# A graph attention and expert kernel: router logits from eight more columns, biases put in PSUM by ScalarE, other group sizes

## The chip, the cores and the metric

One core of a Trainium2 chip runs the whole program. The metric is the device time of one execution in microseconds (us); of several executions the median counts. SyncE (SP) issues most DMAs, TensorE (PE) multiplies, VectorE (DVE), ScalarE (ACT) and GpSimd (POOL) do the rest, each from its own queue in order, synchronised by semaphores.

## What is computed

6250 nodes of 256 features, 200000 edges sorted by receiver. A layer norm, a graph attention with 8 heads of 32 over the edges, an output projection and the residual; then a layer norm, a router that sends each node to two of eight experts, and the experts' two matrices with the residual. Cut from the reference:

```
qkv = layernorm(x) @ W_qkv.T + b_qkv
att = einsum('mhd,mhd->mh', Q[receivers], K[senders]) / sqrt(32)
out = segment_softmax_sum(att, V[senders], receivers)
x = x + out @ W_ff.T + b_ff
xn = (x - mu) * rsqrt(var + eps) * gamma + beta
logits = xn @ Wr + br;  top 2 of 8, softmax over the two
h = gelu(xn @ W1[e] + b1[e]);  y_e = h @ W2[e] + b2[e]
x = x + sum over the two experts of w_e * y_e
```

## The kernel before

The nodes are padded to 49 blocks of 128 rows. Four phases follow each other, each with one program per engine, and a barrier between them.

**Preparation** (`phase_prepare`). DVE normalises blocks of x in place; PE turns each block (`turn`, L529) and multiplies it with the transposed W_qkv (`project`, L539: 512 columns, then 256), ScalarE copies the turned block (L610), DVE adds the bias and puts q into `acc` and k, v into a tile that SP writes to DRAM (`biased`, L340 and L342). Beside it DVE and PE make the tables of the edges. `small_inputs` loads the router's and the experts' small vectors after block 7; nothing waits for them before the end of the phase.

**Attention** (`phase_attention`) gathers k and v of the senders over GpSimd's queue and leaves, per block, the weighted sum of v (256 columns) and the sum of weights (8 columns, `HEADS`) in `acc`, 264 columns a block (`W`).

**Node stage** (`phase_node`). One step per block n, each engine in the order of its own loop. DVE divides by the sums (`normalized`, L1190, giving `o`, two blocks ahead); PE turns it (`turn_outputs`, L1413), ScalarE copies it (`copy_outputs`, L1361), PE multiplies with W_ff and adds b_ff by a product of one row of ones with b_ff (`project`, L1422 and L1423) into one of two PSUM banks `yp`; DVE adds x (`node_rows`, L1198, semaphore y1) and takes the moments (L1202, L1206). SP writes the row out and loads x eight blocks ahead.

Blocks form groups (`SIZES`). After a group's last block ScalarE takes the root (`roots`, L1368), DVE the scales (`scales`), ScalarE writes normalised rows z (`rows`, L1378), two blocks a step (`ROW_PAIRS`); SP writes z to DRAM for the experts, PE turns z (`turn_rows`, L1442), ScalarE copies that (`copy_rows`, L1386) and PE multiplies it with the router's weights, scaled by gamma (`route`, L1456). When all of a group's logits are there, DVE's `gate` (L1253 to L1289), some 22 small operations that mostly wait for each other, finds the top two and each node's place in the list of its expert; in the middle it waits for PE's running counts (`positions`, L1464 and L1465). GpSimd then scatters node number and weight into the table of places, two indirect DMAs a block (L1161). At the end `map_places` and `fill_places` read the table back.

```
for n in range(END):
    for q in pairs_at(n, 3):
        turn_rows(q)
    if n < BLOCKS:
        project(n)
    if n + 1 < BLOCKS:
        turn_outputs(n + 1)
    ...
    for t in groups_at(n - 1, 3):
        positions(t)
    for q in pairs_at(n, 3):
        route(q)
```

That is PE's loop; the lags (`pairs_at`, `groups_at`) set at which step the z pairs of a group and its gate come, the gate three steps and half a group's size after the group's last block.

**Experts** (`phase_experts`). 56 pairs of 128 places are gathered from z, turned, scaled, multiplied with the weights of their expert (L1603, L1611) and added to the output. It begins when the places are known.

Of the kernel before, what the change touches and what calls it, by code (L numbers as in the profile page):

```python
# [76 lines left out]
ROW_PAIRS = [(t, i, tuple(range(FIRST_OF[t] + 2 * i, min(FIRST_OF[t] + 2 * i + 2, LAST_OF[t] + 1))))  # L77
             for t in range(len(SIZES)) for i in range(-(-SIZES[t] // 2))]
# [33 lines left out]
def phase_prepare(nc, core, d):  # L112
# [5 lines left out]
    with ExitStack() as st:  # L118
# [4 lines left out]
        wqkvT = sb("p_wqkvT", [P, KC, 3 * D], F32)  # L123
# [3 lines left out]
        mv = sb("p_mv", [P, 2, SB, 2], F32)  # L127
        std = sb("p_std", [P, 2, SB], F32)
# [47 lines left out]
        emptied = core.sem("p_emptied")  # L176
# [10 lines left out]
        names = ("stats", "mv", "std", "rstd", "xh", "tp", "xhT", "qkvp", "qkv")  # L187
# [15 lines left out]
        def ff_chunk(n):  # L203
            c, k = n // KC, n % KC
            return w_rows[:, 3 * KC + c, k * P:(k + 1) * P], core.wffT[:, k, c * P:(c + 1) * P]
# [4 lines left out]
        with nc.Block() as block:  # L210
# [20 lines left out]
            def _(sp):  # L231
# [22 lines left out]
                def small_inputs():  # L254
# [3 lines left out]
                    sp.dma_start(core.b_ff[:, :], d["b_ff"].unsqueeze(0)).then_inc(small_in, 16)  # L258
                    sp.dma_start(core.br[:, :], d["br"].partition_broadcast(P)).then_inc(small_in, 16)
                    sp.dma_start(core.wr[:, :, :], d["Wr"].rearrange("(k p) e -> p k e", p=P)).then_inc(small_in, 16)  # L260
                    sp.dma_start(core.b1_rows[:, :], d["b1"].rearrange("e (c p) -> (e c) p", p=P)
                                 ).then_inc(small_in, 16)
                    for k in range(KC):
                        for tile, name in ((core.gamma, "gamma"), (core.beta, "beta")):
                            sp.dma_start(tile[:, k:k + 1], d[name][k * P:(k + 1) * P].rearrange("(p a) -> p a", a=1)
                                         ).then_inc(small_in, 16)

                def row_table():
# [4 lines left out]
                             ).then_inc(x_in[0], 16)  # L273
                dst_first = d["edges"][:, P:P + 1]
# [6 lines left out]
                for n in range(BLOCKS):  # L281
                    sp.wait_ge(s["qkv"], n + 1)
                    sp.dma_start(d["kv_table"][n * P:(n + 1) * P, :], kv[:, n % SB, :]).then_inc(kv_out[n % SB], 16)
                    if n == 7:
                        small_inputs()
# [8 lines left out]
                sp.wait_ge(small_in, 16 * (5 + 2 * KC))  # L294
# [4 lines left out]
            def _(dve):  # L299
# [16 lines left out]
                def aggregate(t):  # L316
                    for j in range(SB):
                        dve.wait_ge(s["stats"], t * SB + j + 1)
                        if t >= 2:
                            dve.wait_ge(s["std"], t - 1)  # L320
                        dve.bn_aggr(mv[:, t % 2, j, :], stats[:, t % 2, j, :]).then_inc(s["mv"], 1)

                def invert(t):
                    dve.wait_ge(s["std"], t + 1)
                    dve.reciprocal(rstd[:, t % 2, :], std[:, t % 2, :]).then_inc(s["rstd"], 1)

                def normalize(t, js):
                    for j in js:
                        dve.wait_ge(s["rstd"], t + 1)
                        row = x_t[:, t % 3, j, :]  # L330
                        dve.tensor_scalar(row, row, mv[:, t % 2, j, 0:1], rstd[:, t % 2, j:j + 1], ALU.subtract,
                                          ALU.mult).then_inc(s["xh"], 1)

                def biased(n):
# [7 lines left out]
                    dve.tensor_tensor(kv[:, n % SB, :], qp[n % 2][:, D:3 * D], b_qkv[:, D:3 * D],  # L342
                                      ALU.add).then_inc(s["qkv"], 1)

# [11 lines left out]
                def group_sizes():  # L356
                    dve.wait_ge(cnt_ps, 1)
                    then(dve.tensor_scalar(T[:, :], sums_ps[:, 0:NB1], -1.0, 0.0, ALU.add, ALU.max))
# [115 lines left out]
                invert(0)  # L474
                normalize(0, range(SB))
                count_tiles()
                for n in range(BLOCKS):
# [17 lines left out]
                    if n == 5:  # L495
                        tiles_of_visits()
                    if n == 16:
# [24 lines left out]
            def _(pe):  # L522
# [10 lines left out]
                def project(n):  # L533
# [3 lines left out]
                    for lo, hi in ((0, 512), (512, 768)):  # L537
# [3 lines left out]
                    mm.then_inc(s["qkvp"], 1)  # L541

# [22 lines left out]
                pe.wait_ge(wt_used, WT)  # L565
                for n in range(BLOCKS):
# [3 lines left out]
                    if n == 0:  # L570
                        pe.wait_ge(step, 1)
                        pe.matmul(sums_ps[:, 0:NB1], core.ones[:, :], cnt[:, :], start=True, stop=True
                                  ).then_inc(cnt_ps, 1)
                    if 4 <= n < 4 + WTF:
# [11 lines left out]
            def _(act):  # L586
# [12 lines left out]
                def roots(t):  # L599
                    act.wait_ge(s["mv"], (t + 1) * SB)  # L600
                    if t >= 2:
                        act.wait_ge(s["rstd"], t - 1)
                    act.activation(std[:, t % 2, :], mv[:, t % 2, :, 1], ACT.Sqrt, bias=core.eps[:, :]
# [414 lines left out]
def phase_node(nc, core, d):  # L1018
# [3 lines left out]
    with ExitStack() as st:  # L1022
# [11 lines left out]
        zT = sb("n_zT", [P, 2, 2 * KC, P], F32)  # L1034
        eps2 = sb("n_eps2", [P, 1], F32)
        betas = sb("n_betas", [P, KC, P], F32)
        wr = sb("n_wr", [P, KC, EXPERTS], F32)
        br = sb("n_br", [P, EXPERTS], F32)
# [43 lines left out]
        z_tp = ps("n_z_tp", [P, 2 * KC, P], F32)  # L1082
        lp = [ps(f"n_lp{i}", [P, 512], F32) for i in range(2)]
        POS = 256
# [5 lines left out]
            "o", "o_tp", "oT", "yp", "y1", "stats", "mv", "std", "rstd", "shift", "z", "z_tp", "zT", "lg")}  # L1090
        iotas, made, turned_small, small_done, b1_copied = (core.sem("n_" + n) for n in (
            "iotas", "made", "turned_small", "small_done", "b1_copied"))
# [8 lines left out]
        def group_of(n):  # L1101
            return max(t for t in range(GROUPS_OF) if FIRST_OF[t] <= n)

        def pairs_at(step, lag):

            return [q for q, (t, i, _) in enumerate(ROW_PAIRS) if LAST_OF[t] + lag + i == step]

        def groups_at(step, lag):
# [595 lines left out]
```

## Time and profile before

| what | value |
|---|---|
| median of 3 runs | 3072.43 us (3066.48 to 3079.42) |
| the profiled execution | 3066.79 us, span 3065.0 us |
| busy, whole span | PE 2717.5, DVE 2306.2, POOL 2009.1, ACT 1956.0 us |
| mean granted clock of PE | 0.941 |

Engines are PE (products), PEld (its weight loads), DVE, ACT, POOL, SP; a name with q is the engine's queue of instructions that are not counted as busy. A product of 32-bit numbers stands as two records, so `x4` after L1422 is the two products of a block. A timeline row gives the start, the time until the last of its x instructions ends, the instruction (out<-in, shape), and in brackets the idle time before it with what ended it; a busy time by stretch gives for each engine the busy us with the number of instructions, then PE's granted clock (1.00 is 2.4 GHz, 0.50 is 1.2), the DMA engines' busy share and GB/s. A group row gives busy us and mean ns of one, then the idle time before them, by releaser.

### The profile page before, as it was taken

What the parts mean: (1) busy time and instruction counts of PE and PEld (TensorE: products, weight loads), DVE (VectorE), ACT (ScalarE), POOL (GpSimd) and SP (SyncE); (2) the same over time, 40 slices, a digit from 0 to 9 for tenths busy, and PEclk for the clock granted to TensorE, in tenths of its full rate; (3) what the DMA queues carried; (4) which work ended last, traced back from release to release, by engine and by line L of the source; (5) the groups of instructions that cost most, each with busy time, mean ns of one, the idle gap of its engine ahead of it and who ended that gap; (6) DMA issues with size and microseconds to landing.
All of it is one profiled execution on the core that took longest, in us unless ns stands there. A gap on an engine that the chain in (4) does not pass through costs nothing. (4 is left out here: it accounts for less than half of the span.)

```text
span 3065.0 us, 53539 instructions
## 1 busy us (share of the span) xinstructions
PE 2717.5 (89%) x12426; PEld 2075.5 (68%) x12426; DVE 2306.2 (75%) x5201; ACT 1956.0 (64%) x5986; POOL 2009.1 (66%) x2023
## 2 busy tenths in 40 slices
PE   8978899888989999999988999988977896599998
PEld 5546676666767667667766767666754564488887
DVE  7759999999999999999999999999973434233333
ACT  1158888888888888888888888888852222222222
POOL 2057777777777777777777777777750244477776
PEclk9989999999999999999999999999985755799999
DMA  5667777777777777777777777777781361444442
GB/s 175 146 181 214 212 212 213 214 212 213 214 211 214 212 214 212 213 213 213 212 213 214 213 214 213 211 212 214 213 145 33 88 126 49 118 67 68 66 67 38
DMA packets 240904, 529.19 MB, mean 173 GB/s; under 512 B 63523, under 2 KB 121622, under 8 KB 240375
## 3 DMA queue, kind: packets, MB, share of 16 engines
q0 software_dynamic: 158576, 464.36, 55.3%
q1 hardware_dynamic: 75383, 54.76, 7.3%
q10 hardware_dynamic: 6672, 6.95, 0.7%
q8 instruction: 109, 1.79, 0.2%
q14 instruction: 164, 1.34, 0.1%
HBM read 485.66 MB, written 43.90 MB: 173 GB/s over the span
## 5 line engine op out<-in xcount | busy, mean ns | idle before, releaser
L724 POOL DMA_INDIRECT a_kv_ring<-kv_table,a_meta x1664 | 1595.2, 959 | 619.4 <-issue 452.9
L871 PE MATMUL a_total<-a_kv_ring,a_onehot 128*128 128x264 f32 x3328 | 945.7, 408 | 161.7 <-DVE a_total L818 147.4
L855 PE MATMUL a_q_edge<-acc,a_onehotT 128*128 x3328 | 895.6, 392 | 37.9 <-DVE a_prod L740 22.9
L871 PEld LDWEIGHTS a_total<-a_kv_ring,a_onehot 128*128 128x128 f32 x3328 | 578.2, 194 | 286.4 <-DVE a_kv_ring L806 170.2
L855 PEld LDWEIGHTS a_q_edge<-acc,a_onehotT 128*128 128x128 f32 x3328 | 588.2, 191 | 237.6 <-issue 175.1
L740 DVE TENSOR_TENSOR a_prod<-a_q_edge,a_kv_ring 128x512 f32<-128x512 f32 x832 | 568.0, 683 | 184.4 <-DVE a_att L749 102.5
L942 ACT ACTIVATE a_onehot<-iota_bf,a_meta 128x128 f32<-128x128 bf16 x1664 | 576.1, 402 | 10.6 <-DMA a_meta<-meta_table 10.6
L806 DVE TENSOR_TENSOR a_kv_ring<-a_p,a_kv_ring 128x512 f32<-128x512 f32 x832 | 563.4, 678 | 18.0 <-ACT a_p L983 17.8
L961 ACT COPY acc<-a_total 128x264 f32 x832 | 314.7, 378 | 391.3 <-PE a_total L871 352.6
L749 DVE TENSOR_REDUCE a_att<-a_prod 128x16 f32<-128x512 f32 x832 | 558.3, 671 | 0.4
L952 ACT ACTIVATE a_onehot<-a_onehot,ones 128x256 f32<-128x256 f32 x832 | 434.2, 522 | 0.1
L963 ACT ACTIVATE a_total<-a_total,keep 128x264 f32<-128x264 f32 x831 | 385.7, 464 | 0.0
L926 ACT COPY a_onehotT<-a_tp 128x256 f32<-128x256 f32 x832 | 308.4, 371 | 36.4 <-PE a_tp L842 33.5
L842 PE MATMUL a_tp<-ident,a_onehot 128*128 128x128 f32 x1664 | 320.7, 275 | 3.2 <-ACT a_onehot L952 3.2
L842 PEld LDWEIGHTS a_tp<-ident,a_onehot 128*128 128x128 f32 x1664 | 236.2, 142 | 89.2 <-ACT a_onehot L952 4.1
L1626 ACT ACTIVATE e_hT<-e_hp,b 128x256 f32<-128x256 f32 x224 | 104.5, 473 | 267.6 <-PE e_hp L1603 267.3
L1161 POOL DMA_INDIRECT place_table<-g_record,g_place_i x98 | 94.8, 967 | 173.1 <-DVE g_place_i L1283 145.4
L1535 POOL DMA_INDIRECT out<-e_y,places x112 | 180.1, 1608 | 38.8 <-issue 32.9
L1603 PE MATMUL e_hp<-e_xnT,w 128*128 128x256 f32 x896 | 203.7, 381 | 0.0
L1611 PE MATMUL e_yp<-w,e_hT 128*128 128x256 f32 x896 | 202.5, 379 | 0.0
L1558 DVE TENSOR_SCALAR e_xnT<-e_tp,gamma,beta 128x256 f32<-128x256 f32 x112 | 55.7, 540 | 189.7 <-PE e_hp L1603 179.8
L1611 PEld LDWEIGHTS e_yp<-w,e_hT 128*128 128x128 f32 x896 | 170.6, 190 | 22.8
(264 smaller groups left out, 2375.0 us busy)
## 6 DMA issues: line engine op xcount, KB each, us to landing
a_kv_ring<-kv_table,a_meta POOLq DMA_INDIRECT x1664, 3.7
kv_table<-p_kv SPq DMA_DIRECT2D x49, 256.0 KB, 2.5
w<-in_W SPq DMA_DIRECT2D x16, 512.0 KB, 4.8
a_begins<-begins_table SPq DMA_DIRECT2D x104, 64.5 KB
n_x<-in_x SPq DMA_DIRECT2D x49, 128.0 KB, 2.8
out<-acc SPq DMA_DIRECT2D x49, 128.0 KB
z_table<-n_z SPq DMA_DIRECT2D x49, 128.0 KB, 4.7
p_x_t<-in_x ACTq DMA_DIRECT2D x6, 896.0 KB, 5.6
```

Of the source, the lines that this page charges most:

```text
L724: pool.indirect_dma_start(kv_ring[:, 2 * slot + u, :], None, d["kv_table"], bass.IndirectOffsetOnAxis(ap=meta[:, c, 2 * n + u:2 * n + u + ...
L740: dve.tensor_tensor(prod[:, n % 2, :].rearrange("p (u k) -> p u k", u=2), q_edge[slot % 3][:, :].rearrange("p (u k) -> p u k", u=2), kv_ri ...
L749: dve.tensor_reduce(att[:, c, n * 2 * HEADS:(n + 1) * 2 * HEADS], prod[:, n % 2, :].rearrange("p (g k) -> p g k", k=DH), X, ALU.add).then_ ...
L806: dve.tensor_tensor(v, p.unsqueeze(3).to_broadcast([P, 2, HEADS, DH]), v, ALU.mult).then_inc(pv_done, 1)
L842: mm = pe.transpose(tp[s % 2][:, u * P:(u + 1) * P], onehot[:, (c * STEPS + s) % RING_STEPS, u, :], core.ident[:, :])
L855: mm = pe.matmul(q_edge[(c * STEPS + s) % 3][:, u * D:(u + 1) * D], onehotT[:, s % 2, u, :], core.acc[:, bass.ds(blk * W + (W + HEADS), D) ...
L871: mm = pe.matmul(total[:, 0:W], onehot[:, slot, u, :], kv_ring[:, 2 * slot + u, D - HEADS:2 * D], start=False, stop=True, skip_group_check ...
L942: ins = act.activation(onehot[:, slot, u, :], core.iota_bf[:, :], ACT.Abs, scale=-1.0, bias=receiver[:, u:u + 1])
L952: act.activation(onehot[:, slot, :, :], onehot[:, slot, :, :], ACT.Relu, scale=-1.0, bias=core.ones[:, 0:1]).then_inc(onehot_done, 1)
L961: act.copy(core.acc[:, bass.ds(blk * W, W)], total[:, 0:W])
L963: act.activation(total[:, 0:W], total[:, 0:W], ACT.Copy, scale=core.keep[:, bass.ds(at(STEPS, n - LAG), 1)]).then_inc(kept, 1)
L1611: mm = pe.matmul(yp[half][:, 0:D], hT[:, c, half * P:(half + 1) * P], core.w2[:, e, c, :], start=(c == 0), stop=(c == HC - 1))
```

## The change

The router's logits no longer come from z. The output product gets eight more columns: W_ff times the gamma-scaled router weights, computed once in preparation (`router_products`), so that a block's product is 264 wide and its first eight columns are the attention's part of the raw logits. The part of x comes from eight more columns in the projection of preparation: x normalised times the same weights, rescaled by the standard deviation (`biased`, `x_logits`) and corrected for mean and b_ff (`x_parts`). DVE adds both (`node_rows`), and `gate` subtracts the mean times the column sums and multiplies with 1/std before it adds the bias. z is still made and written, but neither turned nor multiplied any more.

b_ff is no longer a product: ScalarE copies it, with eight zeros in front, into the PSUM bank of block n + 2 (`biases`) once y1 of block n is there, and `project` accumulates on it. For the first two blocks PE puts it there by a product with the identity.

The groups are 4, 4, 5, 6, 8, 11 and 11 blocks instead of nine of 3 to 7, a gate comes two steps after its group's last block, and the lists `ROW_PAIRS`, `pairs_at` and `groups_at` give way to `rows_at` and `gates_at`. In preparation the router's weights and gamma are loaded before the first edges, the other small inputs after block 4 instead of 7, and waited for at block 9.

```
-SIZES = (3, 4, 7, 7, 7, 7, 7, 4, 3)
+SIZES = (4, 4, 5, 6, 8, 11, 11)
...
 def biased(n):
...
+    dve.tensor_scalar(core.x_logits[:, n, :], qp[n % 2][:, 3 * D:3 * D + EXPERTS], std[:, n:n + 1], None,
+                      ALU.mult).then_inc(s["x_logits"], 1)
...
+def router_rows():
+    dve.wait_ge(router_in, 16 * (1 + KC))
+    for k in range(KC):
+        ins = dve.tensor_scalar(wqkvT[:, k, 3 * D:], wr_raw[:, k, :], core.gamma[:, k:k + 1], None, ALU.mult)
+    ins.then_inc(routed, 1)
...
+def x_parts(t):
+    lo, hi = t * SB, (t + 1) * SB
+    then(dve.tensor_tensor(bias_x[:, :, :], mv[:, lo:hi, 0].unsqueeze(2).to_broadcast([P, SB, EXPERTS]),
+                           core.wr_sums[:, :].unsqueeze(1).to_broadcast([P, SB, EXPERTS]), ALU.mult))
+    then(dve.tensor_tensor(bias_x[:, :, :], bias_x[:, :, :],
+                           moved[:, :].unsqueeze(1).to_broadcast([P, SB, EXPERTS]), ALU.add))
+    dve.wait_ge(s["x_logits"], hi)
+    then(dve.tensor_tensor(core.x_logits[:, lo:hi, :], core.x_logits[:, lo:hi, :], bias_x[:, :, :], ALU.add))
...
 def project(n):
...
-    for lo, hi in ((0, 512), (512, 768)):
+    for lo, hi in ((0, 512), (512, 3 * D + EXPERTS)):
...
+def router_products():
+    pe.wait_ge(spread_done, 1)
...
+    for k in range(KC):
+        pe.matmul(sums_ps[:, 64:72], core.ones[:, :], wqkvT[:, k, 3 * D:], start=(k == 0), stop=(k == KC - 1))
...
 def node_rows(n):
...
-    dve.tensor_tensor(y_at(n), yp[n % 2][:, 0:D], x_t[:, n % XSLOTS, :], ALU.add).then_inc(s["y1"], 1)
+    dve.tensor_tensor(raw_at(n, n + 1)[:, 0, :], yp[n % 2][:, 0:EXPERTS], core.x_logits[:, n, :], ALU.add)
+    dve.tensor_tensor(y_at(n), yp[n % 2][:, EXPERTS:W], x_t[:, n % XSLOTS, :], ALU.add
+                      ).then_inc(s["y1"], 1)
...
 def gate(t):
...
-    dve.wait_ge(s["lg"], hi)
-    dve.wait_ge(small_done, 1)
-    then(dve.tensor_tensor(logits[:, 0:g, :],
-                           lp[t % 2][:, 0:g * EXPERTS].rearrange("p (b e) -> p b e", e=EXPERTS),
-                           over_blocks(br[:, :]), ALU.add))
+    then(dve.tensor_tensor(key[:, 0:g, :], over_experts(mv[:, lo:hi, 0]), over_blocks(core.wr_sums[:, :]), ALU.mult))
+    then(dve.tensor_tensor(left[:, 0:g, :], raw_at(lo, hi), key[:, 0:g, :], ALU.subtract))
+    then(dve.tensor_tensor(key[:, 0:g, :], left[:, 0:g, :], over_experts(rstd[:, lo:hi]), ALU.mult))
+    then(dve.tensor_tensor(logits[:, 0:g, :], key[:, 0:g, :], over_blocks(core.br[:, :]), ALU.add))
...
+def biases(n):
+    act.wait_ge(s["y1"], n - 1)
+    act.copy(yp[n % 2][:, 0:W], core.b_ff[:, :]).then_inc(s["bias"], 1)
...
 def project(n):
...
-        pe.wait_ge(s["y1"], n - 1)
+        pe.wait_ge(s["bias"], n - 1)
     for k in range(KC):
-        pe.matmul(yp[n % 2][:, 0:D], oT[:, n % 3, k, :], core.wffT[:, k, :], start=(k == 0), stop=False)
-    pe.matmul(yp[n % 2][:, 0:D], core.ones[0:1, :], core.b_ff[:, :], start=False, stop=True
-              ).then_inc(s["yp"], 1)
+        mm = pe.matmul(yp[n % 2][:, 0:W], oT[:, n % 3, k, :], core.wffT[:, k, :], start=False,
+                       stop=(k == KC - 1), skip_group_check=True)
+    mm.then_inc(s["yp"], 1)
```

PE's queue in the node loop, from a block's z transposes to its router products (`n_z_tp` turned z, `n_yp` the output product, `n_o_tp` the turned attention output, `n_lp` the logits), before:

```order
L1442 MATMUL n_z_tp<-ident,n_z 128x128 x4
L1422 MATMUL n_yp<-wffT,n_oT 128x256 x2
L1423 MATMUL n_yp<-b_ff,ones 128x256
L1413 MATMUL n_o_tp<-ident,n_o 128x128 x2
L1456 MATMUL n_lp<-n_wr,n_zT 128x8 x4
```

And with the change, at a step where a gate's counts (`n_pos`) stand in the loop:

```order
L1465 MATMUL n_yp<-wffT,n_oT 128x264 x2
L1456 MATMUL n_o_tp<-ident,n_o 128x128 x2
L1473 MATMUL n_pos<-g_chosen,g_before 128x40
L1474 MATMUL n_pos<-g_upto,g_ones 128x40
L1465 MATMUL n_yp<-wffT,n_oT 128x264 x2
```

Every step is now one product of 264 columns and two transposes; only the six steps behind a gate hold two more products.

ScalarE's queue in the node loop around a group's root (`n_std`), before (`n_oT` the copied transposes, `n_z` normalised rows, `n_zT` copied z transposes):

```order
L1368 ACTIVATE n_std<-n_mv,n_eps 128x7
L1361 COPY n_oT<-n_o_tp 128x256 x2
L1378 ACTIVATE n_z<-acc,n_shift,n_rstd 128x256 x2
L1386 COPY n_zT<-n_z_tp 128x512
L1361 COPY n_oT<-n_o_tp 128x256
```

With the change:

```order
L1420 ACTIVATE n_std<-n_mv,n_eps 128x5
L1432 COPY n_yp<-b_ff 128x264
L1413 COPY n_oT<-n_o_tp 128x256
L1432 COPY n_yp<-b_ff 128x264
L1413 COPY n_oT<-n_o_tp 128x256
L1427 ACTIVATE n_z<-acc,n_shift,n_rstd 128x256 x2
L1432 COPY n_yp<-b_ff 128x264
```

The copy of the biases closes every step, behind the root and behind the z rows where there are any.

DVE's queue from the last block's row to the gate behind it, before:

```order
L1198 TENSOR_TENSOR acc<-n_yp,n_x 128x256
L1202 BN_STATS n_stats<-acc 128x6
L1206 BN_AGGR n_mv<-n_stats 128x2
L1253 TENSOR_TENSOR g_logits<-n_lp,n_br 128x56
L1258 TENSOR_REDUCE g_top<-g_logits 128x7
```

With the change:

```order
L1261 TENSOR_TENSOR acc<-n_yp,x_logits 128x8
L1262 TENSOR_TENSOR acc<-n_yp,n_x 128x256
L1267 BN_STATS n_stats<-acc 128x6
L1271 BN_AGGR n_mv<-n_stats 128x2
L1276 RECIPROCAL n_rstd<-n_std 128x11
L1279 SCALAR_TENSOR_TENSOR n_shift<-n_mv,n_rstd 128x11
L1305 TENSOR_TENSOR g_key<-n_mv,wr_sums 128x88
L1307 TENSOR_TENSOR g_left<-acc,g_key 128x88
L1308 TENSOR_TENSOR g_key<-g_left,n_rstd 128x88
L1309 TENSOR_TENSOR g_logits<-g_key,br 128x88
L1312 TENSOR_REDUCE g_top<-g_logits 128x11
```

Behind the last row one gate of eleven blocks is left instead of gates of seven, four and three.

## Rows read from the trace of the kernel before

**Rows 1.** The page's first line: span and instructions.
```profile
span 3065.0 us, 53539 instructions
```

**Rows 2.** Busy us by stretch: PE, PEld, DVE, ACT, POOL; granted clock, DMA share, GB/s.
```profile
168.00:2349.00 2181.00, 1940.19 (x9154) 1482.26 (x9154) 1929.56 (x4057) 1748.94 (x5512) 1595.22 (x1664) 0.98 0.72 205
...
2349.00:2631.00 282.00, 213.80 (x712) 138.37 (x712) 115.99 (x469) 63.38 (x140) 96.47 (x105) 0.58 0.35 81
```

**Rows 3.** Groups by line, node stage: busy, mean ns, idle before, releasers.
```profile
L1198 DVE TENSOR_TENSOR acc<-n_yp,n_x 128x256 f32<-128x256 f32 x49 | 20.8, 424 | 124.3 <-PE n_yp L1423 118.3 <-issue 2.8 <-DMA n_x<-in_x 2.7
```

**Rows 4.** Timeline, a bare step of the node loop: start us, us, instruction, idle before.
```profile
2360.60 2.07 PE L1422 MATMUL n_yp<-wffT,n_oT 128*128 128x256 f32 x4 [0.46 <-ACT n_oT L1361]
...
2362.61 1.22 PE L1423 MATMUL n_yp<-b_ff,ones 1*128 1x256 f32 x2
...
2363.75 0.69 PE L1413 MATMUL n_o_tp<-ident,n_o 128*128 128x128 f32 x2
...
2364.90 2.07 PE L1422 MATMUL n_yp<-wffT,n_oT 128*128 128x256 f32 x4 [0.46 <-ACT n_oT L1361]
```

**Rows 5.** Timeline, a step with two z blocks, from transposes to transposes.
```profile
2458.10 0.69 PE L1413 MATMUL n_o_tp<-ident,n_o 128*128 128x128 f32 x2
...
2464.03 0.69 PE L1413 MATMUL n_o_tp<-ident,n_o 128*128 128x128 f32 x2
```

**Rows 6.** Timeline, the last row, the last gates, the first and last scatter behind.
```profile
2575.73 0.42 DVE L1198 TENSOR_TENSOR acc<-n_yp,n_x 128x256 f32<-128x256 f32 x1 [4.08 <-PE n_yp L1423]
...
2576.75 0.20 DVE L1253 TENSOR_TENSOR g_logits<-n_lp,n_br 128x56 f32<-128x56 f32 x1
...
2582.06 0.17 DVE L1283 CAST g_place_i<-g_place 128x14 int32<-128x14 f32 x1
...
2582.51 0.97 POOL L1161 DMA_INDIRECT place_table<-g_record,g_place_i  x1 [18.86 <-DVE g_place_i L1283]
...
2582.65 0.19 DVE L1253 TENSOR_TENSOR g_logits<-n_lp,n_br 128x32 f32<-128x32 f32 x1
...
2587.46 0.17 DVE L1283 CAST g_place_i<-g_place 128x8 int32<-128x8 f32 x1
...
2616.82 0.97 POOL L1161 DMA_INDIRECT place_table<-g_record,g_place_i  x1 [0.30 <-issue]
```

**Rows 7.** The page's costliest groups: ScalarE's two operations of 264 columns.
```profile
L961 ACT COPY acc<-a_total 128x264 f32 x832 | 314.7, 378 | 391.3 <-PE a_total L871 352.6
...
L963 ACT ACTIVATE a_total<-a_total,keep 128x264 f32<-128x264 f32 x831 | 385.7, 464 | 0.0
```

**Rows 8.** Timeline, a gate of seven blocks in the loop, its begin and DVE's return.
```profile
2475.18 0.20 DVE L1253 TENSOR_TENSOR g_logits<-n_lp,n_br 128x56 f32<-128x56 f32 x1
...
2480.80 0.42 DVE L1198 TENSOR_TENSOR acc<-n_yp,n_x 128x256 f32<-128x256 f32 x1
```

**Rows 9.** Groups by line, preparation from 16 us.
```profile
L340 DVE TENSOR_TENSOR acc<-p_qp,p_b_qkv 128x256 f32<-128x256 f32 x49 | 20.6, 420 | 36.0 <-PE p_qp L539 36.0
...
L539 PE MATMUL p_qp<-p_wqkvT,p_xhT 128*128 128x512 f32 x196 | 94.1, 603 | 1.7 <-DVE p_kv L342 1.7
```

**Rows 10.** Timeline, a step at the full granted clock, and the router's small products.
```profile
2381.81 1.13 PE L1422 MATMUL n_yp<-wffT,n_oT 128*128 128x256 f32 x4
...
2382.87 0.69 PE L1423 MATMUL n_yp<-b_ff,ones 1*128 1x256 f32 x2
...
2383.50 0.44 PE L1413 MATMUL n_o_tp<-ident,n_o 128*128 128x128 f32 x2
...
2384.40 1.13 PE L1422 MATMUL n_yp<-wffT,n_oT 128*128 128x256 f32 x4 [0.46 <-ACT n_oT L1361]
...
2493.91 0.96 PE L1456 MATMUL n_lp<-n_wr,n_zT 128*128 128x8 f32 x8
```

**Rows 11.** The same view: five bare steps, a gate's idle.
```profile
2351.40:2372.40 21.00, 19.58 (x44) 10.57 (x44) 8.98 (x36) 3.16 (x7) 0.00 (x0) 0.50 0.28 87
...
2386.40:2388.40 2.00, 0.19 (x4) 0.08 (x3) 1.76 (x10) 1.36 (x3) 0.00 (x0) 0.75 0.00 0
```

More of the change, by code:

```diff
@@ L175, in phase_prepare @@
         empty = sb("p_empty", [P, COLUMNS, 2], I32)
-        emptied = core.sem("p_emptied")
+        emptied, router_in, routed, spread_done, sums_done, counted = (core.sem("p_" + n) for n in (
+            "emptied", "router_in", "routed", "spread", "sums", "counted"))
+        SMALL = 4 + 2 * KC
         tp = [ps(f"p_tp{i}", [P, 512], F32) for i in range(2)]
@@ new lines, in spread_biases, with router_sums @@
+                def spread_biases():
+                    dve.wait_ge(small_in, 16 * SMALL)
+                    dve.memset(core.b_ff[:, 0:EXPERTS], 0.0)
+                    for k in range(KC):
+                        dve.tensor_scalar(spread[:, 0, k, :], core.ones[:, :], b_ff[:, k:k + 1], None, ALU.mult)
+                        ins = dve.tensor_scalar(spread[:, 1, k, :], core.ones[:, :], core.beta[:, k:k + 1], None, ALU.mult)
+                    ins.then_inc(spread_done, 1)
+                def router_sums():
+                    dve.wait_ge(sums_done, 1)
+                    dve.tensor_copy(core.wr_sums[:, :], sums_ps[:, 64:72])
+                    dve.tensor_copy(moved[:, :], sums_ps[:, 72:80])
+                    dve.tensor_tensor(core.br[:, :], sums_ps[:, 80:88], br_raw[:, :], ALU.add)
+                    dve.tensor_copy(core.wffT[:, :, 0:EXPERTS],
+                                    sums_ps[:, 96:96 + KC * EXPERTS].rearrange("p (k e) -> p k e", k=KC))
+                    then(dve.tensor_copy(core.b1[:, :], sums_ps[:, 128:128 + EXPERTS * HC]))
@@ L496, in _ @@
                         tiles_of_visits()
+                    if n == 9:
+                        spread_biases()
+                    if n == 12:
+                        router_sums()
+                    if j == SB - 2 and t >= 1:
+                        x_parts(t - 1)
+                    if n == BLOCKS - 1:
+                        x_parts(t)
                     if n == 16:
@@ L1474, in _ @@
                         turn_outputs(n + 1)
-                    if n == 0:
-                        small()
-                    for t in groups_at(n - 1, 3):
+                    for t in gates_at(n - 1):
                         positions(t)
-                    for q in pairs_at(n, 3):
-                        route(q)
                 pe.wait_ge(last_done, 1)
-                pe.matmul(lp[0][:, 0:EXPERTS], ones[:, :], carry[:, :], start=True, stop=True).then_inc(count_done, 1)
+                pe.matmul(pos_ps[0][:, 128:128 + EXPERTS], ones[:, :], carry[:, :], start=True, stop=True).then_inc(count_done, 1)
                 pe.wait_ge(gaps_done, 1)
```

207 lines of the change are left out of this document (85 added, 122 removed).

## The prediction

> **What bounds the kernel now.** I read the stretches first, then the order of time inside the third, then its waits. The execution that the trace shows took 3066.79 us around a span of 3065.0 us [rows 1]. Cut by stage [rows 2], attention takes 2181 us and the node stage 282; preparation before them has 168, the experts behind 434. The change writes code in the first and the third alone; attention and experts keep their instructions, and I carry them over unchanged. In the node stage TensorE is busy 213.8 of 282 us at a mean granted clock of 0.58, DVE 116.0, ScalarE 63.4. That DVE is not what holds it is seen in the groups by line: before its row addition at L1198 it sat idle 118.3 us until TensorE's L1423 [rows 3].
>
> The node loop runs one block a step. A bare step [rows 4]: the output product L1422 starts at 2360.60, the bias product L1423 at 2362.61, the transposes L1413 at 2363.75, and the next L1422 at 2364.90, held for its last 0.46 us by ScalarE's copy of the transposes. That is 2.01 + 1.14 + 1.15 = 4.30 us at the granted clock 0.50. A step that also carries two z blocks runs from 2458.10 to 2464.03, 5.93 us, with the router's L1456 and the z transposes L1442 in line on TensorE [rows 5]. The loop goes from about 2351.4 to L1198's last start at 2575.73 [rows 6], 224 us for 49 blocks.
>
> Behind it lies a tail. The gates of the last three groups come after the last row; the last wait of GpSimd on a gate ends at 2582.51, and from there the 28 scatters of the last two groups run end to end, 1.27 us apart, until one pitch behind 2616.82, that is 2618.1 [rows 6]. What follows (reading the places back, the experts) waits for the last of them.
>
> **The change, part by part.**
>
> *The step.* L1423 goes, the z transposes and the router product with their copies go, and L1422 gets 264 columns. From the bare step: 2.01 × 264/256 = 2.07, plus 1.15 from the transposes to the next product, 3.22 us. All 48 steps are then bare ones: 48 × 3.22 = 154.6 us. ScalarE gets the copy of the biases into the bank of two blocks on. No row shows that copy; the nearest are L961, 264 columns out of PSUM in 378 ns, and L963, 264 within PSUM in 464 ns [rows 7]. I take 0.4 us, nearer the plain copy, and cost it at nothing: it waits for a y1 that is a step and a half old when the product needs it, and all of ScalarE's work in the stage is 63.4 us [rows 2], 1.3 a step, from which the copies of the z transposes go; with 0.4 more it fills half of 3.22 us. Without that cover it would be 0.4 × 48 = 19 us. DVE's extra eight columns per row cost some 0.1 us in an engine that waits anyway.
>
> *The gates.* A gate of seven blocks ran from 2475.18 until DVE was back at L1198 at 2480.80, 5.62 us [rows 8]. The change adds three operations of the same shape. A gate of seven has 22 operations and took 5.48 us to its places in the tail [rows 6], 0.25 each, so 6.37 for seven. The gate of four there took 4.98 us, 0.17 a block less; so 5.86 for four, 6.03, 6.20, 6.54 for eight, 7.05 for eleven. Six of the seven now stand inside the loop, straight behind a row, and TensorE waits in it for the chosen blocks. From the end of the product before it, DVE does 1.3 us of row work (1.02 of it from L1198 to the gate in the tail [rows 6], and the o of a later block), the gate, then some 0.9 until the next o is written (two operations of about 0.42); TensorE has two steps, 6.44 us, before it needs that o. So a gate stalls it for its length less 4.2: 1.6, 1.6, 1.8, 2.0, 2.3 and 2.8, together 12 us. Bounds: nothing, if the steps behind make it up, and 37.5 us, the six gates whole.
>
> *The start.* Two products with the identity put the first biases in place: 2.07 us from 2349.2, then the 1.15 of the first transposes, so the first product starts at 2352.4, one us later than now. The last one starts at 2352.4 + 154.6 + 12 = 2519.0, and its row is added by 2521.7 (the product, then 0.65 us until DVE is through), against 2576.15 now: 54.4 us earlier.
>
> *The tail.* From the added row the moments take some 0.6 us, the root on ScalarE and two small operations on DVE another 0.8, an estimate from the 1.02 us in which the trace does L1198 and the moments [rows 6]; the gate of eleven then takes 7.0: places at 2530.1. GpSimd must be free by then: the group before, also 22 scatters, gets its places at step 39, 2352.4 + 39 × 3.22 + 9.2 + 10.7 = 2497.9, and is out 28.2 us later at 2526.1, four us early. So the last 22 scatters start at 2530.4 and end 27.9 us later, at 2558.3. Against 2618.1 that is **59.8 us less**.
>
> *Preparation.* TensorE is the bound there too (DVE sat idle 36.0 us before L340 until L539; TensorE waited only 1.7 us for DVE [rows 9]). Eight more columns on the second half of the projection: the 512 columns of the first half took 94.1 us of records [rows 9], so 8/512 of that, 1.5 us. The router's products are eleven small ones, 22 records at 0.12 us, the pitch of eight records of L1456 at full clock [rows 10], 2.6 us; bounds 1 and 8, the latter at the 0.36 us of the half-clock records. DVE gets 49 scalings, 7 sums of three and the spreading. Most falls into its idle; where it already holds TensorE up, around the long masks, I take 0.14 on seven steps and one x_parts of three operations at 0.25, 1.7 us, bounds 0 and 4. The router's rows stand before the first normalisation and wait for three small loads queued behind the first x on SP, which DVE waits for anyway. Nothing, bounds 0 and 3. The small inputs are now waited for at block 9 instead of at the end; SP issues them at block 4, five blocks before, some 15 us where 49 blocks take 168. Nothing. Sum **+5.8 us**, bounds 2 and 16.
>
> **Sum.** 3066.8 − 59.8 + 5.8 = 3012.8 us. The traced execution lies 5.6 us under the median shown (3072.43), so for a median I add half of that: **3015 us**. The measurement tells about 0.5%, 15 us, from no change.
>
> **The clock.** In the 21 us from 2351.4 TensorE was busy 19.6 and the granted clock stayed 0.50, the 1.2 GHz level [rows 11]; at a gate that left it nearly idle it fell, 0.75 in the mean of those 2 us [rows 11]. The rises stand where z transposes and wide products lay close together, and the change takes those transposes away. So I price the new steps at 1.2 GHz. The Trainium skill says the opposite (TensorE: Matmul & The Clock Gate, "What's actually happening"): the default state is throttled, and activity releases the throttle. By that the new loop, busy about seven eighths of each step with no long gap, would run at 2.4 GHz and the sum would be the first rival's; the bare steps of this trace, busier still, did not rise.
>
> **The rivals.**
>
> 1. *The clock rises in the loop.* At 1.00 a step [rows 10] would be 1.06 × 264/256 + 0.90 = 1.99 us, a gate would stall G − 1.8, together 26.7, the last row would be there by 2475, and GpSimd would become the bound: group six's 22 scatters end at 2488, the last at 2516, 102 us before now, 2971 us. But each gate would leave TensorE idle, as that one did before the clock fell [rows 11]. Up for half of the time: **2992 us**. For it: without the thin bias product, one row deep, the steps are packed with full ones. Against: the 21 us at 0.50.
>
> 2. *The gates stand in the path whole.* DVE hands out o, y1 and the places in one queue; if TensorE's two steps of lead do not exist (a copy on ScalarE held by a z row, say), all 37.5 us count: **3041 us**. Against it: now too TensorE runs on under a gate: when DVE came back at 2480.80 its product was there, with no idle before it [rows 8].
>
> 3. *Slower: the hand-over of the bias bank becomes the loop.* Product, row addition, ScalarE's copy and the next product in one bank are a ring over two steps: 2.07 + 0.65 + c + 0.2 us. It binds where that exceeds 6.44, c over 3.5 us, and the kernel is slower than now only where a step costs 4.4 us, c over 5.9. That is thirteen times L963; at c = 7 the step is 4.96 and the time 3012.8 + 48 × 1.74, about **3096 us**. Only z rows that wait for their slots in front of the copy could do it, every step.
>
> 4. *The removed work was not the bound.* If something unseen (loads, writes) held the steps near 4.3 us, 3012.8 + 48 × 1.1 gives about 3065, no change. Against: the idle of DVE ends with TensorE, and DMA is at 0.35 in the stage [rows 2].
>
> **Chances.** Forecast 0.64, rival 1 0.18, rival 2 0.12, rival 3 0.03, rival 4 0.03. The forecast's own bounds are 3005 to 3030. The range reaches down past rival 1's half case, to 2982, and up to most of rival 2, 3038. Faster by over 0.5%: 0.94; within: 0.03; slower: 0.03.
>
> **What the profile after should show.** The step from output product to output product 3.2 us, at a granted clock of 0.50; no wait of TensorE for ScalarE's bias copy beyond a few us; six waits for the chosen blocks, with 1.6 to 2.8 us lost around each; the last row near 2527 (the preparation's 5.8 us included) and the last scatter near 2564, 22 without a gap before it; preparation 5 to 6 us longer. Wrong would be a clock of 1.00 in the loop (rival 1), gate steps over 10 us long (rival 2), or a steady wait for the bias copy (rival 3).

## The result and the profile after

The changed kernel took **2983.85 us** (median of 4, 2980.61 to 2986.10) against 3070.43 of the kernel before (median of 4): ratio 0.971, interval 0.969 to 0.974. Forecast were 3015 us in a range of 2982 to 3038. The direction was right and so was the place of the gain; the size was not: the gain was 87 us and the forecast 57. The range held it by 2 us, and only because its lower end had been set by a rival's time. The profiled execution took 2982.14 us.

Busy time by stretch of the changed kernel: preparation, attention, node stage, experts, then the node loop alone; columns as in [rows 2].

```profile
0.00:175.20 175.20, 154.68 (x561) 92.66 (x561) 128.90 (x421) 30.23 (x103) 16.77 (x27) 0.99 0.56 150
175.20:2356.40 2181.20, 1952.36 (x9154) 1487.75 (x9154) 1927.38 (x4057) 1749.59 (x5512) 1595.00 (x1664) 0.97 0.73 205
2356.40:2546.70 190.30, 92.01 (x315) 59.76 (x315) 115.53 (x484) 62.64 (x156) 96.65 (x106) 0.72 0.59 120
2546.70:2980.30 433.60, 414.26 (x2020) 364.23 (x2020) 143.76 (x336) 113.49 (x231) 300.49 (x227) 0.98 0.42 75
2359.60:2496.60 137.00, 88.33 (x304) 57.60 (x304) 98.48 (x420) 54.35 (x140) 67.70 (x70) 0.78 0.75 150
```

Attention and experts are as long as before. The node stage went from 282 to 190 us; preparation, cut at the same place of its work, from 168 to 175. The row that was not expected is the last: a granted clock of 0.78 in the node loop. By the same view the loop of the kernel before had 0.60:

```profile
2351.40:2575.70 224.30, 203.70 (x664) 130.82 (x664) 93.05 (x363) 56.72 (x127) 67.72 (x70) 0.60 0.42 96
```

Timeline of TensorE in the changed kernel: two bare steps at full clock, a gate of four blocks, the steps behind it. L1465 is the output product, L1456 the transposes, L1473 the counts of a gate.

```profile
2369.74 1.16 PE L1465 MATMUL n_yp<-wffT,n_oT 128*128 128x264 f32 x4 [0.81 <-ACT n_oT L1413]
2370.73 0.38 PE L1456 MATMUL n_o_tp<-ident,n_o 128*128 128x128 f32 x2
2371.58 1.16 PE L1465 MATMUL n_yp<-wffT,n_oT 128*128 128x264 f32 x4 [0.46 <-ACT n_oT L1413]
2372.57 0.38 PE L1456 MATMUL n_o_tp<-ident,n_o 128*128 128x128 f32 x2
2376.30 0.21 PE L1473 MATMUL n_pos<-g_chosen,g_before 128*128 128x32 bf16 x1 [3.35 <-DVE g_upto L1324]
...
2376.41 2.10 PE L1465 MATMUL n_yp<-wffT,n_oT 128*128 128x264 f32 x4
...
2380.01 2.12 PE L1465 MATMUL n_yp<-wffT,n_oT 128*128 128x264 f32 x4 [0.46 <-ACT n_oT L1413]
...
2383.03 1.99 PE L1465 MATMUL n_yp<-wffT,n_oT 128*128 128x264 f32 x4 [0.46 <-ACT n_oT L1413]
...
2385.70 1.16 PE L1465 MATMUL n_yp<-wffT,n_oT 128*128 128x264 f32 x4 [0.46 <-ACT n_oT L1413]
```

A step at full clock is 1.84 us (2369.74 to 2371.58), at half clock 3.02 (2380.01 to 2383.03); forecast were 3.22. At this gate TensorE waits 3.35 us, comes back at half clock (2.10 us for a product that takes 1.16 at full clock), and is at full clock again in the fourth product. All six gates in the loop show a fall, two to five slow products and a rise. The fall does not always come in the wait: behind the second gate the first product still took 1.13 us and the next 2.13, behind the fourth 1.34 and 2.13.

The tail, timeline of GpSimd in the changed kernel, first scatters of the last two groups and the last scatter:

```profile
2476.34 0.97 POOL L1224 DMA_INDIRECT place_table<-g_record,g_place_i  x1 [7.63 <-DVE g_place_i L1337]
...
2505.86 0.97 POOL L1224 DMA_INDIRECT place_table<-g_record,g_place_i  x1 [1.84 <-DVE g_place_i L1337]
...
2532.54 0.97 POOL L1224 DMA_INDIRECT place_table<-g_record,g_place_i  x1 [0.30 <-issue]
```

I measure the node stage from the end of attention's last product to one pitch (1.27 us) behind the last scatter. Before that is 2348.40 to 2618.09, 269.7 us [rows 6]; now 2355.81 to 2533.81, 178.0. So the stage gave 91.7 us where 59.8 were forecast, and preparation took 7.2 more (its last block's row at 171.88 instead of 164.69) where 5.8 were. That makes 84.5 of the 84.7 us between the spans. Attention ends at places up to 7 us apart (2348.4 to 2355.8) in executions whose preparation and attention are the same, so the single executions below are compared by this length. Two executions of the same node stage differ in it too: 205.9 and 207.4 us (before_full_bias and one_line), 178.0 and 180.9 (the changed kernel and spread_router). A difference of 3 us between single executions therefore shows nothing.

### The profile page after: what moved, and what is told of

Same layout as the page of the kernel before. It is cut to its first block and busy times, and to the rows that moved or that the text cites. A ratio compares the mean times of both kernels' runs of the same rounds, so it can differ in the third digit from the quotient of the medians.

```text
span 2980.3 us, 52781 instructions
## 1 busy us (share of the span) xinstructions
PE 2613.3 (88%) x12050; PEld 2004.4 (67%) x12050; DVE 2315.6 (78%) x5298; ACT 1955.9 (66%) x6002; POOL 2008.9 (67%) x2023
## 5 line engine op out<-in xcount | busy, mean ns | idle before, releaser
L1608 PEld LDWEIGHTS e_hp<-e_xnT,w 128*128 128x128 f32 x896 | 166.8, 191 | 20.6
```

Source lines behind the costliest of these rows:

```text
L1608: mm = pe.matmul(hp[c][:, 0:PAIR], core.w1[:, e, k, c * P:(c + 1) * P], xnT[:, k, :], start=(k == 0), stop=(k == KC - 1))
```

## The experiments

Two theories were set against rivals. **D** (depth): the clock rose because the b_ff product, one row deep (one row of each operand is summed over, instead of 128), had gone. **G**: the end is GpSimd's, whose 98 scatters of 1.27 us need 124.5 us in all.

### The b_ff product, one row or 128 rows deep

Run row_bias puts the thin product back into the changed kernel, full_bias a deep one of the same columns:

```
-        pe.wait_ge(s["bias"], n - 1)
+        pe.wait_ge(s["y1"], n - 1)
...
+    row_bias:  pe.matmul(yp[n % 2][:, 0:W], core.ones[0:1, :], core.b_ff[0:1, :], start=False, stop=True)
+    full_bias: pe.matmul(yp[n % 2][:, 0:W], core.ident[:, :], core.b_ff[:, :], start=False, stop=True)
-        biases(n + 2)
```

> The changed kernel with b_ff added on TensorE again by a product one row deep per block (264 columns), no copies on ScalarE. Theory D (depth: TensorE's clock rose in the changed loop because the thin product is gone, and only products over all 128 rows let it rise): granted clock 0.50 from the first gate on at the latest, step 4.2 us (1.92 product + 1.15 thin product + 1.10), last row near 2571, last scatter ending near 2607, time about 3058 us. Rival B (busy: the clock rose because the z transposes and router products no longer break up the steps, TensorE's busy time is what matters): the clock rises as in the changed kernel, step 1.84 + 0.5 = 2.35 us, time about 3009 us.

> As the run before, but the product that adds b_ff is 128 rows deep (identity times b_ff spread over the rows), the same number of columns. Theory D: the clock rises to 1.00 a few steps after each gate as in the changed kernel, step 2.35 us, time about 3009 us, 50 us less than with the thin product. Rival B: no difference between this and the thin product, whatever both give.

Measured: 3052.76 us with the thin product (3058 expected) and 2981.55 with the deep one. Timeline of TensorE with the thin product, one step (L1463 output product, L1464 b_ff, L1454 transposes):

```profile
2417.58 2.13 PE L1463 MATMUL n_yp<-wffT,n_oT 128*128 128x264 f32 x4 [0.46 <-ACT n_oT L1413]
2419.64 1.24 PE L1464 MATMUL n_yp<-b_ff,ones 1*128 1x264 f32 x2
2420.81 0.69 PE L1454 MATMUL n_o_tp<-ident,n_o 128*128 128x128 f32 x2
```

and with the deep one, two steps:

```profile
2414.14 1.16 PE L1463 MATMUL n_yp<-wffT,n_oT 128*128 128x264 f32 x4 [0.46 <-ACT n_oT L1413]
2415.14 0.61 PE L1464 MATMUL n_yp<-b_ff,ident 128*128 128x264 f32 x2
2415.58 0.38 PE L1454 MATMUL n_o_tp<-ident,n_o 128*128 128x128 f32 x2
2416.43 1.16 PE L1463 MATMUL n_yp<-wffT,n_oT 128*128 128x264 f32 x4 [0.46 <-ACT n_oT L1413]
```

Busy time by stretch, the node loop with the thin product:

```profile
2353.50:2568.00 214.50, 190.20 (x400) 94.71 (x398) 98.38 (x421) 39.71 (x93) 73.50 (x76) 0.50 0.37 95
```

and with the deep one:

```profile
2356.90:2496.10 139.20, 96.94 (x401) 68.70 (x399) 98.25 (x421) 39.76 (x93) 65.80 (x68) 0.94 0.61 147
```

As many instructions on TensorE, 0.50 against 0.94: rival B (busy time decides) falls, D holds. With the thin product TensorE is busy 89% of the loop and slow throughout. In the kernel before it was even busy without a gap from 2388.4 to 2397.0, thin product, transposes and router products, at a granted clock of 0.50. D as I had worded it (only products over all 128 rows let the clock rise) goes too far: in the kernel before the clock did rise in steps with z blocks, and stood at 1.00 from 2380.0 to 2386.4 with the thin product in every step [rows 10]. What the runs show is that it did not rise in bare steps with the thin product, and does in the same steps with a deep one. The deep run came out 27 us below its expectation: I had kept the gates' cost of the changed kernel, but here the products behind three of the six gates (the first, second and fourth) ran at full clock at once, and behind the others one or two were slow; the other steps are the 2.28 us shown. The deep product on TensorE is thus about as fast as the copy on ScalarE, not faster: its steps are longer (2.28 against 1.84), its slow products fewer, and its node stage was 182.2 us against 178.0.

### The same in the kernel before

before_full_bias changes only the operands of the product (and loads b_ff to all partitions); before_act_bias takes the copy on ScalarE instead, and keeps z transposes, router products and groups; one_line is before_full_bias again, timed.

```
-                    pe.matmul(yp[n % 2][:, 0:D], core.ones[0:1, :], core.b_ff[:, :], start=False, stop=True
+                    pe.matmul(yp[n % 2][:, 0:D], core.ident[:, :], core.b_ff[:, :], start=False, stop=True
```

> The kernel before with one thing different: its b_ff product is 128 rows deep (identity times b_ff spread over the rows) instead of one. As many products and columns as before. Theory D: the clock rises in the bare steps, which then take 2.6 us instead of 4.3; gates cost more because they are no longer hidden; node stage 20 to 45 us shorter, time 3020 to 3047 us. Rival B: nothing changes, 3067 us.

> The kernel before with only b_ff moved: ScalarE copies it into the PSUM bank of two blocks on, no b_ff product; z transposes, router products and groups stay. Theory D: the clock rises in the bare steps, which take 1.8 us; steps with a z pair about 1 us more; node stage some 50 us shorter, time about 3017 us. Rival B (the removed z transposes are what raised the clock): clock 0.50 in bare steps of 3.0 us, time about 3045 us.

> The kernel before with its b_ff product 128 rows deep, timed again for an interval (one execution of it took 2997.72 us): theory D has 2994 to 3002 us, a ratio of 0.975 to 0.978 to the kernel before, some 70 of the 87 us that the whole change gains.

Measured: 2997.72 and 2995.58 us, and timed 3000.35 against 3065.92 us of the kernel before in those runs, ratio 0.979, interval 0.977 to 0.981. The loop by stretch with the deep product in the kernel before:

```profile
2347.50:2507.10 159.60, 124.83 (x665) 99.79 (x664) 91.60 (x364) 56.86 (x127) 67.68 (x70) 0.94 0.55 134
```

and with ScalarE's copy in the kernel before:

```profile
2348.90:2506.30 157.40, 120.70 (x568) 94.67 (x568) 91.79 (x364) 70.19 (x174) 67.96 (x70) 0.78 0.56 136
```

665 instructions on TensorE against 664 in the loop of the kernel before, and 0.94 against 0.60. D holds here too. With the copy, beside z transposes that stay, the clock is 0.78 as in the changed kernel, so it is not their absence that raised it. The sizes were again too careful: 64 us less in the node stage, not 20 to 45. Swapping the operands of one product gives most of what the whole change gives; the ratio of the timed runs puts it at 66 us.

### The groups

six_groups and old_groups change only the sizes in the changed kernel:

```
-SIZES = (4, 4, 5, 6, 8, 11, 11)
+six_groups: SIZES = (9, 9, 8, 8, 8, 7)
+old_groups: SIZES = (3, 4, 7, 7, 7, 7, 7, 4, 3)
```

> The changed kernel with groups of 9, 9, 8, 8, 8, 7 blocks instead of 4, 4, 5, 6, 8, 11, 11. Theory G (the end is GpSimd's: group six's 22 scatters and the last 22 run behind each other, 1.27 us each, whatever TensorE does): the last gate leaves 14 scatters, the last scatter ends near 2518 instead of 2538, time about 2966 us. Rival S (the gates' stalls of DVE and TensorE set the end, 7 us each): one gate less in the loop, 7 us earlier, about 2977 us.

> The changed kernel with the group sizes of the kernel before (3, 4, 7, 7, 7, 7, 7, 4, 3), all else as changed. If the new sizes bring part of the gain: later end, 2990 us or more. By theory G the sizes 11 and 11 at the end cost what they save in gates: two gates more in or behind the loop, 7 us each, but only 14 scatters behind the last large gate instead of 22: node stage (end of attention to end of the last scatter) 171 to 178 us against 178.0, time 2976 to 2984 us.

Measured: 2960.39 and 2977.73 us; node stage 164.7 and 175.7 against 178.0. Timeline of GpSimd with six groups: the first scatter of each group that waited for its places.

```profile
2380.88 1.00 POOL L1224 DMA_INDIRECT place_table<-g_record,g_place_i  x1 [30.98 <-DVE g_place_i L1337]
...
2405.23 0.96 POOL L1224 DMA_INDIRECT place_table<-g_record,g_place_i  x1 [1.73 <-DVE g_place_i L1337]
...
2452.75 0.97 POOL L1224 DMA_INDIRECT place_table<-g_record,g_place_i  x1 [4.58 <-DVE g_place_i L1337]
...
2474.91 0.97 POOL L1224 DMA_INDIRECT place_table<-g_record,g_place_i  x1 [2.11 <-DVE g_place_i L1337]
```

Behind the first group GpSimd is idle 8.4 us here, in the changed kernel 33 (six waits between 1.84 and 7.63); its first scatter comes 10 us later, 32.5 us after the end of attention against 22.3. The rows end 4 us earlier (136.7 us from the end of attention to the last row, 140.8 in the changed kernel) and the scatters 13: G holds. The sizes of the change itself gained nothing over the old ones: the rows end 13.4 us earlier with them (140.8 against 154.2), but from the last row to the end of the scatters it is 37.2 us instead of 21.6. Small groups at the start leave GpSimd idle, large ones at the end pile its work up.

### Keeping the clock up, and the b_ff product in the gap

warm_gates fills TensorE's wait at a gate with products; first_bias puts the deep b_ff product in front of the wait for the copied transposes:

```
 warm_gates, in positions(t):
+                    for i in range(5 + SIZES[t] // 4):
+                        pe.matmul(id_ps[:, 0:W], core.ident[:, :], core.wffT[:, 0, :], start=True, stop=True)
                     pe.wait_ge(chosen_done, t + 1)
 first_bias, in project(n):
+                    pe.matmul(yp[n % 2][:, 0:W], core.ident[:, :], core.b_ff[:, :], start=True, stop=False)
                     pe.wait_ge(s["oT"], n + 1)
```

> The changed kernel with products into an unused PSUM bank put before TensorE's wait for the chosen blocks, 6 of 264 columns for the groups of four and five up to 7 for eleven, some 3 to 3.5 us of work at full clock, which fills the wait. Theory D: the clock stays at 1.00 over the gates, the two to four steps of 3 us behind each become 1.84, some 3 us a gate and six gates; last row near 2478, but by theory G the last scatters wait for GpSimd, which still has group six: last scatter near 2519, time about 2964 us. Rival: the clock falls all the same (the wait for n_o behind the gate is what drops it), and the filling only delays: 2984 us or a little more.

> The changed kernel with b_ff again a product on TensorE, 128 rows deep, put before the wait for ScalarE's copy of the transposes (in the 0.46 us that TensorE idles there each step) instead of behind the output product; no copy of biases on ScalarE. Theory: it costs 0.5 of work in a wait of 0.46 us, step 1.9 us, and the clock stays at 1.00 over most gates as in the run with the deep product behind: last row near 2475, last scatter near 2518 held by GpSimd, time about 2963 us. Rival: TensorE waits for y1 of two blocks before, so the product does not fit into the gap: step 2.28 us as in that run, 2981 us.

warm_gates took 2983.83 us, no gain, with a node stage of 185.9 us (3.4 of the 7.9 us over the changed kernel lie in its first four steps, which ran at half clock). The rival's time and its fall of the clock came; its reason, the wait for o, is not shown. Timeline of TensorE there, the first gate:

```profile
2370.29 2.84 PE L1473 MATMUL n_id_ps<-wffT,ident 128*128 128x264 f32 x12
2373.81 0.19 PE L1476 MATMUL n_pos<-g_chosen,g_before 128*128 128x32 bf16 x1 [0.69 <-DVE g_upto L1324]
...
2373.91 1.13 PE L1465 MATMUL n_yp<-wffT,n_oT 128*128 128x264 f32 x4
2376.35 0.44 PE L1456 MATMUL n_o_tp<-ident,n_o 128*128 128x128 f32 x2 [1.31 <-DVE n_o L1253]
2377.25 2.05 PE L1465 MATMUL n_yp<-wffT,n_oT 128*128 128x264 f32 x4 [0.46 <-ACT n_oT L1413]
```

The filling carries the clock over the first product behind the gate (1.13 us at all six gates, in the changed kernel only at the second), but TensorE waits again for o, 1.31 us here and up to 1.66, and the next product is slow at every gate. Why the clock outlives three gates with the deep product in each step and none here stays open.

first_bias took 2971.35 us. The step there is 1.84 us with the b_ff product in it:

```profile
2363.31 1.16 PE L1464 MATMUL n_yp<-wffT,n_oT 128*128 128x264 f32 x4
2364.31 0.38 PE L1454 MATMUL n_o_tp<-ident,n_o 128*128 128x128 f32 x2
2364.53 0.61 PE L1461 MATMUL n_yp<-b_ff,ident 128*128 128x264 f32 x2
2365.15 1.16 PE L1464 MATMUL n_yp<-wffT,n_oT 128*128 128x264 f32 x4
```

It lies wholly in the wait for ScalarE. The step is no shorter than in the changed kernel; what is shorter is the way back behind the gates, where one to three products are slow instead of two to five, and the granted clock of the loop is 0.86 instead of 0.78. The rows end 11.4 us earlier (129.4 us after attention's end against 140.8), the scatters only 6.4 (171.6 against 178.0), since the groups stayed: theory G's limit, which I had put 8 us lower.

### The small products of preparation

```
-                    if n == 10:
-                        router_products()
+                    if 10 <= n < 13 + KC:
+                        router_products(n - 10)
```

> The changed kernel with the router's small products of the preparation spread over the steps of blocks 10 to 14 instead of all after block 10. Theory D: the narrow products (8 columns) still take 2.7 us of TensorE, but the granted clock no longer falls behind them, so the product that took 4.47 us there takes 2.77: preparation 1.7 us shorter. Rival: the 4.47 us product was held by something else (a copy, DVE), preparation as long as now. Time 2982 against 2984 us, readable in the trace alone.

Timeline of TensorE in preparation, the changed kernel: last of the small products, next projection, the one behind.

```profile
52.76 0.24 PE L609 MATMUL r_sums_ps<-ident,p_b_rows 32*128 32x32 f32 x1
52.93 0.44 PE L580 MATMUL p_tp<-ident,p_x_t 128*128 128x128 f32 x2
53.20 4.47 PE L590 MATMUL p_qp<-p_wqkvT,p_xhT 128*128 128x512 f32 x8
57.51 0.38 PE L580 MATMUL p_tp<-ident,p_x_t 128*128 128x128 f32 x2
```

With the products spread:

```profile
50.76 0.51 PE L601 MATMUL r_sums_ps<-p_wqkvT,ones 128*128 128x8 f32 x4
51.12 0.41 PE L582 MATMUL p_tp<-ident,p_x_t 128*128 128x128 f32 x2
51.37 2.77 PE L592 MATMUL p_qp<-p_wqkvT,p_xhT 128*128 128x512 f32 x8
```

The projections behind the pieces now take 2.77 us, so the run of small products was what slowed the one. This is not D: those products are eight columns wide but 128 rows deep. The row of block 16, the first behind the last piece in both, comes at 70.19 instead of 71.85 us, 1.7 earlier as expected, but from block 17 to 40 only 1.1 are left; the last block's comes at 168.42 instead of 171.88, 3.5 earlier, of which 2.3 appear only from block 41 on, for a reason not known. The time was 2978.92 us, one execution.

### Together

best_a joins first_bias, spread_router and groups of 8, 8, 7, 7, 7, 6, 6; best_b also sets each gate one step earlier:

```
-            return [t for t in range(GROUPS_OF) if LAST_OF[t] + 2 == step]
+            return [t for t in range(GROUPS_OF) if LAST_OF[t] + 1 == step]
```

> The changed kernel with three things together: the deep b_ff product in front of the wait for the copied transposes (no ScalarE copy), groups of 8, 8, 7, 7, 7, 6, 6, the router's small products of the preparation spread over five steps. Theory G with D: GpSimd's 98 scatters (124.5 us) run with little idle from the first gate on; node stage some 155 us against 178.0 of the changed kernel, preparation 1.7 to 2.3 us shorter: 2955 to 2960 us. Rival (the gates' stalls add up, seven instead of six in groups of eight and less): no better than the six groups alone, 2960 us or more.

> As the run before, with every gate one step earlier (one step after its group's last block instead of two). If GpSimd's chain from the first gate on sets the end, all places come one step of 1.84 us earlier and so does the end: 2953 to 2958 us. If DVE has to wait for ScalarE's root right behind the row, about 0.4 us a gate, seven gates take the gain back: as the run before.

best_a took **2955.91 us** (median of 5), ratio to the kernel before 0.964, interval 0.962 to 0.966, which does not meet that of the changed kernel, 0.969 to 0.974. Its node stage is 156.8 us. GpSimd behind its first group, timeline:

```profile
2382.18 1.01 POOL L1233 DMA_INDIRECT place_table<-g_record,g_place_i  x1 [29.03 <-DVE g_place_i L1346]
...
2403.51 0.97 POOL L1233 DMA_INDIRECT place_table<-g_record,g_place_i  x1 [1.24 <-DVE g_place_i L1346]
...
2459.78 0.96 POOL L1233 DMA_INDIRECT place_table<-g_record,g_place_i  x1 [0.61 <-DVE g_place_i L1346]
...
2507.13 0.97 POOL L1233 DMA_INDIRECT place_table<-g_record,g_place_i  x1 [0.30 <-issue]
```

1.85 us of idle in 126: the stage is now GpSimd's from the first gate on. best_b took 2960.25 us, ratio 0.966, interval 0.964 to 0.968, so no gain is seen. In its profiled execution the first places come 2 us earlier, as expected, and DVE waits once 6.2 us for a load of x; the waits for the root that I had named are 0.4 us in all, so that is not what takes the gain. Whether the wait for x is, one trace does not show.

## Why the prediction was right in kind and short in size

Node stage, one execution each, from the end of attention to the end of the last scatter (steps of under 3 us are not more than the difference between executions of one kernel):

| kernel | us | step |
|---|---|---|
| before | 269.7 | |
| b_ff product deep (before_full_bias) | 205.9 | −63.8 |
| b_ff by ScalarE instead (before_act_bias) | 203.5 | −2.4 |
| router out of the loop, gates two steps behind (old_groups) | 175.7 | −27.8 |
| the new sizes (the change) | 178.0 | +2.3 |

- **What bounds the loop.** Right: TensorE did, and the gain is where it was placed: from the end of attention to the last row 227.3 us became 140.8, from there to the end of the scatters 42.4 became 37.2.
- **The sum.** Its two terms of the loop missed in opposite directions: 48 steps were put at 154.6 us and would be 88.3 at the 1.84 measured, the gates at 12 and cost 46.5. That the error was no larger than 32 us is luck, and so is the range that held it: the forecast's own bounds, 3005 to 3030, did not.
- **The clock.** This is the step that failed: "So I price the new steps at 1.2 GHz", because "the bare steps of this trace, busier still, did not rise". Those steps were busy with a product one row deep, which the profile counts as busy time like any other. With it the bare steps stayed at 0.50; without it, or with it 128 rows deep, the loop ran at 0.78 and 0.94. Rival 1 named the reason ("without the thin bias product ... packed with full ones") and got 0.18; it is what happened. Its 2992 us for half the time at full clock is 8 us over the result: its step of 1.99 measured 1.84, its stall of 4.1 to 5.3 us measured 3.0 to 4.1 (2371.58 to 2376.41 less a step; 5.98 less a step at the gate of eleven), and the slow steps behind each gate it had only in the half. The Trainium skill's rule (TensorE: Matmul & The Clock Gate, "What's actually happening"), that activity releases a throttled clock, gave the right sign for the new loop, at 0.78. Taken as busy time it does not hold here: row_bias was busy 89% of its loop at 0.50.
- **The step.** Booked as −1.14 us for the product that goes. But with the deep product, which stays on TensorE, the loop is as short within 3 us: 143.4 us to the last row in full_bias, 140.8 in the change. What went is the half clock, not the work.
- **ScalarE's copy.** Right: 379 ns each (forecast 0.4), and no wait of TensorE for it. Rival 3 fell.
- **The gates.** Their lengths held: 5.6 us for four (2372.23 to 2377.86; forecast 5.86), 7.2 for eleven (forecast 7.0). Their stall, 1.6 to 2.8 us, rested on two slow steps of lead; at full clock the lead is shorter. By the products' starts each of the first five costs 6.5 to 7.3 us over its steps, most of it wait and half clock, the sixth 12.4, where ScalarE also waited 3.19 us for a slot of z. That is 46.5 us for six gates, more than the 37.5 of rival 2, because the half clock behind them counts in.
- **The tail.** Right: 36.8 us from the end of the last row's addition to the end of the scatters (37.2 from its start), forecast 36.6. GpSimd was free just in time, 1.84 us of idle instead of four.
- **Preparation.** 7.2 us instead of 5.8: the small products took 2.40 us (50.53 to 52.93, forecast 2.6), but the projection behind took 4.47 instead of 2.77, at a granted clock of 0.60 from 53.2 to 57.5. The same blind spot, at its second place.

## What to carry to other kernels

Before a product is costed by its time, look at the granted clock of the stretch and at what the engine does in it: a loop whose steps carry a busy but thin product can stay at half clock throughout (0.50 in row_bias), and a bias that is spread to 128 rows was 64 us cheaper than a bias of one row. When the engine that bounds a loop becomes faster, price everything that lived in its shadow again, the gates and the GpSimd queue here, and choose group sizes by the new bound. An order of work that fills a wait (the b_ff product ahead of the copied transposes) was worth more here than moving the work to an idle engine, a node stage of 171.6 us against 178.0, one execution each.

## What the hardware showed that I had not expected

- The granted clock of a loop went from 0.60 to 0.94 with the same number of instructions on TensorE, by the depth of one product of three. A deep product of 256 or 264 columns takes 0.44 us until the next instruction at full clock; the thin one of 256 took 0.63 at full clock [rows 10] and 1.14 at half [rows 4]. So the thin product was also the slower one at either clock: with 264 columns at half clock it took 1.17 (row_bias), the deep one 0.88 (full_bias, behind its third gate).
- The clock also fell without any idle time, behind 20 records of products of eight columns and a transpose of 32: it stood at 1.00 from 50.5 to 53.2 and at 0.60 from 53.2 to 57.5, 4.47 us for a projection of 2.77.
- It fell at all six gates of the changed kernel, and at three of six with the deep product behind each output product, after waits of 3.35 to 4.47 us and of 2.92 to 4.03. In the second it held after 3.24 us at the fourth gate and fell after 3.09 at the third. What decides there was not found out.
